# Maxima transposed in four pieces, and two vector operations moved from GpSimd to VectorE, in a windowed-attention and spectral-FFN kernel

## The chip, the cores and the metric

The kernel runs on one core of one Trainium2 chip. The metric is the device time of one execution in microseconds. Every time below comes from the runs of the kernel or from one profiled execution.

## The reference

The input x has 2 x 8192 tokens of 512 features. The layer adds two normalized branches to it:

```python
x = x + layernorm(attn(layernorm(x)))      # 16 heads of 32
x = x + layernorm(ffn(layernorm(x)))
# attn: qkv = x @ w_qkv
#   local:  softmax over a window of 64 keys around each query (-32 .. +31)
#   global: softmax over every 64th key of the sequence (128 keys)
#   (local + global) @ w_out + b_out
# ffn: real(ifft(fft(x) @ w_complex)) + bias
```

The FFN is linear, so the kernel builds one real 512x512 matrix for it.

## The kernel before

Three phases follow each other. The first (to about 1115 us) normalizes x and computes q, k and v; the second builds the FFN's matrix; both are untouched by the change. The third, attention_phase, begins near 1225 us and runs to the end.

Matrix products keep the accuracy of float32 by splitting operands into a high part (float32r, TensorE's fast form) and a low part (the difference): `ot_hi` and `ot_lo` are the two parts of the attention's output, `th` and `tl` those of the normalized x1 before the FFN, and each projection group is three matmuls (line 995).

The third phase works on 32 chunks of 512 tokens and, in each, on 4 groups of 4 heads: 128 steps s. A step has these items:

- `max` 0 to 7: scores with the queries on the partitions, two heads and one tile of 128 queries each, into two of three banks `ps_max` (line 915), plus a mask (line 918). `maxr` 0 to 7 on VectorE (lines 827, 828) takes the largest of the local and of the global part into `mx`. A `max` waits until VectorE has taken the maxima that had its banks.
- `mt`: TensorE turns the 32 columns of `mx` (local or global, 4 heads, 4 tiles) into rows (line 924), ScalarE copies them with the sign changed into `mt` (line 778), and two DMAs write them into rows 97 and 98 of `qs`, the stack of queries, so that the later score matmuls subtract the maximum.
- `loc` 0 to 3, `last`, `glob` 0 to 3: scores with the keys on the partitions (lines 935, 943, 949) into two banks `ps_sc` in turn; `mt` and `tr` use the same two banks. ScalarE exponentiates (lines 759, 766, 772); GpSimd zeroes what lies outside the window with affine selects (lines 705, 708, 711).
- `pvl` 0 to 4, `pvgs`, `pvgo`: values and sums of the exponentials, in matmuls on 32-column tiles of the array, four heads side by side (lines 967, 973, 979).
- `oc`, `sums`, `rglob`, `rloc`, `og`, `ol`, `osum`: the output is copied, the sums are inverted, and both parts are scaled and added. `ot` on ScalarE rounds the result to `ot_hi` (line 791); `otl` on GpSimd forms `ot_lo` (line 723).

When a chunk's four steps are done, its 4 tiles pass through `out` (the output projection), `outa`, `outs` (bias and statistics), `rs0`, `y`, `ya` (first residual), `x1`, `rs1`, `x1n` (second normalization), `tr`, `trl` (transposes at line 1004 and the split), `ffn`, `ffna`, `ffns`, `rs2`, `z`, `za` (second residual), interleaved with later steps. The statistics are a bn_stats and a bn_aggr on VectorE (lines 813, 815); `rstd` on GpSimd adds epsilon (line 694), raises to -1/2 (line 696) and multiplies with the mean (line 698). It runs three times for each of 128 tiles.

The order of the work is written out by hand. Each item has a place in units of which a step has eight; a step's items get 8 s plus the place in the tables MAXIMA, SCORES, VALUES and LATE, a chunk's items 32 (c + 1) + 4 i plus that in OUT_AT, FFN_AT and TAIL. `timeline()` sorts them into ORDER, and every engine walks ORDER and issues its own items, in order, with semaphore waits between engines. SyncE does the same for the loads: the stack of step s + 4 is loaded into the place of that of step s when its last use has been scored (LAST_USE).

Of the kernel before, what the change touches and what calls it, by code (L numbers as in the profile page):

```python
# [20 lines left out]
F32 = mybir.dt.float32  # L21
F32R = mybir.dt.float32r
# [5 lines left out]
P = 128  # L28
# [509 lines left out]
def attention_phase(nc, x, v_d, m_hi, m_lo, wo_hi, wo_lo, xb, yb, p_glob, qk0, stacks, out):  # L538

    with ExitStack() as ctx:  # L540
# [13 lines left out]
        mx = [sb(f"mx{u}", [P, 2, 4, TILES], F32) for u in range(2)]  # L554
        mt = sb("mt", [8 * TILES, P], F32R)
# [45 lines left out]
        def at_least(eng, s, n):  # L601

            if n > 0:
                eng.wait_ge(s, n)

        MAXIMA = (-12.81, -11.26, -10.56, -9.74, -8.61, -7.49, -6.9, -6.1)
        TAKEN = 0.12
        SCORES = (("mt", 0, -4.23), ("loc", 0, -0.65), ("loc", 1, 0.87), ("loc", 2, 1.16), ("loc", 3, 5.18),
                  ("last", 0, 5.77), ("glob", 0, 1.84), ("glob", 1, 2.44), ("glob", 2, 2.81), ("glob", 3, 5.4))
        VALUES = (("pvl", 0, 3.67), ("pvl", 1, 3.73), ("pvl", 2, 6.64), ("pvl", 3, 7.14), ("pvl", 4, 7.63),  # L610
                  ("pvgs", 0, 8.23), ("oc", 0, 8.33), ("sums", 0, 9.08), ("pvgo", 0, 9.82), ("rglob", 0, 9.46),
                  ("og", 0, 9.75), ("rloc", 0, 13.65), ("ol", 0, 14.11), ("osum", 0, 14.12))
        LATE = (("ot", (21.84, 18.21, 19.35, 14.23)), ("otl", (21.91, 22.79, 18.96, 14.23)))
        OUT_AT = ((9.01, 9.05, 10.17, 10.85), (8.33, 9.39, 9.57, 9.91))
        FFN_AT = ((24.77, 24.89, 26.47, 26.72), (24.83, 25.25, 25.81, 25.91))
        TAIL = (("outa", (10.03, 9.93)), ("outs", (11.88, 10.87)), ("rs0", (12.88, 12.9)), ("y", (13.42, 15.19)),
                ("ya", (13.77, 15.33)), ("x1", (15.58, 17.37)), ("rs1", (15.82, 17.46)), ("x1n", (17.75, 18.99)),
                ("tr", (19.4, 19.48)), ("trl", (19.76, 19.98)), ("ffna", (27.15, 27.29)), ("ffns", (27.74, 28.27)),
                ("rs2", (28.11, 28.38)), ("z", (33.81, 35.69)), ("za", (34.37, 35.77)))
# [22 lines left out]
        LAST_USE = max((("loc", 3, 1), ("last", 0, 0), ("glob", 3, 0)), key=lambda use: unit(GROUPS, *use))  # L642
# [8 lines left out]
        with nc.Block() as block:  # L651
            @block.sync
            def _(sp):
# [11 lines left out]
                def item(name, s, i):  # L665
# [8 lines left out]
                    if (name, i) == LAST_USE[:2] and s + GROUPS < STEPS:  # L674

                        sp.wait_ge(sc_scored, unit(s, *LAST_USE) + 1)
                        stacks.load(sp, s // GROUPS + 1, s % GROUPS)
# [376 lines left out]
```

## Time and profile before

| | us |
|---|---|
| median of 3 runs | 3778.02 |
| lowest, highest | 3775.18, 3778.91 |
| profiled execution, its own time | 3778.02 |
| its span, first to last instruction | 3775.7 |

Lines L... are lines of the kernel. A matmul record begins when the matmul starts and lasts until its modelled end, so records overlap; the distance from one start to the next is what a matmul costs when TensorE is never without work. A shape such as `128*32 128x128 f32` is 128 rows by 32 columns of weights, then the streamed operand. PEld is the weight load, which runs beside the matmul before it. A name stands for all its buffers; `qk` is also the local exponentials `p_loc`, `v` the global ones `p_glob`, and `xb` also the buffer `yb`, because they share memory.

### The profile page before, as it was taken

The page shows a single profiled execution, that of the slowest core. Times are in us where ns is not written, and L with a number is a line of the kernel's source. Part 1 is how long each engine was busy: PE and PEld are TensorE (multiplying, and loading weights), DVE is VectorE, ACT ScalarE, POOL GpSimd, SP SyncE. Part 2 cuts the span into 40 slices and gives each one's busy share as a digit, 9 for nine tenths or more (in the row PEclk, how much of TensorE's full clock was granted, in tenths as well). Part 3 has the DMA queues.
Part 4 walks back from the last instruction along what each step waited for, and adds up shares of the span by engine and source line. Part 5 has one row for each costly group of instructions (what it writes and reads, how often), then busy time and mean ns, then how long its engine had stood idle before and what let it go on. Part 6 is the DMA issues. An engine that isn't in the chain of part 4 may idle for free.

```text
span 3775.7 us, 77146 instructions
## 1 busy us (share of the span) xinstructions
PE 3697.7 (98%) x28480; PEld 2682.5 (71%) x28480; DVE 2319.9 (61%) x5331; ACT 1587.6 (42%) x3094; POOL 1928.3 (51%) x3087
## 2 busy tenths in 40 slices
PE   8999999999999899999999999999999999999997
PEld 6888888888874566666666666666666666666675
DVE  4333333333323567777777777777777777777774
ACT  3222222222220344555555555555555555555554
POOL 0000000000000367777777777777777777777777
PEclk9999999999999899999999999999999999999999
DMA  4554455445556456666666666666666666666651
GB/s 154 191 200 169 165 200 191 166 176 200 184 204 155 96 129 152 151 140 142 144 148 145 139 148 153 151 140 141 144 149 145 139 149 149 152 140 140 144 119 40
DMA packets 421938, 574.34 MB, mean 152 GB/s; under 512 B 41688, under 2 KB 186216, under 8 KB 421624
## 3 DMA queue, kind: packets, MB, share of 16 engines
q1 hardware_dynamic: 413080, 567.94, 57.1%
q8 instruction: 194, 3.18, 0.4%
q10 hardware_dynamic: 8256, 2.16, 0.2%
q14 instruction: 120, 0.98, 0.1%
q0 software_dynamic: 288, 0.08, 0.0%
HBM read 364.74 MB, written 203.23 MB: 150 GB/s over the span
## 4 chain that ended last, share of the span: by engine, by line
PE 62%; POOL 1%; ACTq 1%; ACT 0%; DVE 0%; issue 0%; POOLq 0%
PE ps_misc L995 19%; PE ps_max L915 10%; PE ps_sc L935 6%; PE ps_o L967 6%; PE ps_max L918 5%; PE ps_s L967 4%; PE ps_sc L949 4%; PE ps_o L979 3%; PE ps_s L973 3%; PE ps_sc L1004 1%; ACTq L782 1%; PE ps_sc L924 1%; PE ps_sc L943 1%; ACT qk L759 0%; POOL rsb L696 0%
## 5 line engine op out<-in xcount | busy, mean ns | idle before, releaser
L827 DVE TENSOR_REDUCE mx<-ps_max 128x2 f32<-128x256 f32 (+1 forms) x1365 | 485.0, 355 | 489.8 <-PE ps_max L918 466.7
L759 ACT ACTIVATE qk<-ps_sc 128x384 f32<-128x384 f32 (+1 forms) x1024 | 418.9, 461 | 666.0 <-PE ps_sc L935 663.3
L828 DVE TENSOR_REDUCE mx<-ps_max 128x2 f32<-128x384 f32 (+1 forms) x1365 | 612.6, 449 | 0.0
L915 PE MATMUL ps_max<-ks,qs 97*128 97x384 f32 x2048 | 569.1, 357 | 15.1 <-DVE mx L828 13.1
L915 PEld LDWEIGHTS ps_max<-ks,qs 97*128 97x128 f32 x2048 | 368.6, 192 | 180.9 <-DVE mx L828 127.1
L705 POOL TENSOR_SCALAR_AFFINE_SELECT qk<-qk 128x512 f32<-128x512 f32 (+1 forms) x512 | 298.5, 583 | 282.6 <-ACT qk L759 282.5
L371 PE MATMUL po<-ht_hi,w_hi 128*128 128x512 f32 x1024 | 405.6, 396 | 1.5 <-ACT ht_hi L248 1.5
L371 PE MATMUL po<-ht_hi,w_lo 128*128 128x512 f32 x1024 | 400.3, 391 | 0.0
L371 PE MATMUL po<-ht_lo,w_hi 128*128 128x512 f32 x1024 | 399.8, 390 | 0.0
L772 ACT ACTIVATE v<-ps_sc 128x512 f32<-128x512 f32 x512 | 298.2, 596 | 152.4 <-PE ps_sc L949 150.2
L918 PE MATMUL ps_max<-mask,ident_b 128*128 128x192 bf16 x2048 | 352.9, 254 | 0.0
L708 POOL TENSOR_SCALAR_AFFINE_SELECT qk<-qk 128x512 f32<-128x512 f32 x512 | 324.9, 635 | 35.1
L750 ACT ACTIVATE xb<-xb,nmb,rsb 128x512 f32<-128x512 f32 x384 | 311.2, 811 | 72.8 <-POOL nmb L698 72.8
L935 PE MATMUL ps_sc<-qs,ks 99*128 99x192 f32 (+1 forms) x2048 | 333.3, 285 | 0.0
L935 PEld LDWEIGHTS ps_sc<-qs,ks 99*128 99x128 f32 x2048 | 279.7, 192 | 50.5 <-issue 39.1
L813 DVE BATCH_NORM_STATS2 bnb<-xb 128x6 f32<-128x512 f32 x384 | 262.5, 684 | 3.2 <-POOL xb L731 2.9
L967 PE MATMUL ps_o<-qk,vw 128*32 128x192 f32 (+1 forms) x4096 | 254.9, 321 | 0.0
L967 PE MATMUL ps_s<-qk,ones 128*32 128x192 f32 (+1 forms) x4096 | 248.5, 315 | 0.0
L918 PEld LDWEIGHTS ps_max<-mask,ident_b 128*128 128x128 bf16 x2048 | 120.3, 100 | 163.8 <-issue 162.7
L696 POOL TENSOR_TENSOR rsb<-veb,mhalf_b 128x1 f32<-128x1 f32 x384 | 218.5, 569 | 31.9
L995 PE MATMUL ps_misc<-wo_hi,ot_hi 128*128 128x512 f32 x512 | 227.0, 443 | 5.5 <-POOL ot_lo L723 4.0
L334 DVE TENSOR_TENSOR o_lo<-po,o_hi 128x512 fp32r<-128x512 f32 x128 | 88.5, 692 | 233.1 <-ACT o_hi L260 233.1
(114 smaller groups left out, 7507.5 us busy)
## 6 DMA issues: line engine op xcount, KB each, us to landing
ks<-k_hi_d SPq DMA_DIRECT2D x256, 288.0 KB
qs<-q_hi_d SPq DMA_DIRECT2D x256, 256.0 KB
ks<-k_lo_d SPq DMA_DIRECT2D x128, 288.0 KB
xb<-in_L_attn_x SPq DMA_DIRECT2D x132, 256.0 KB, 3.5
q_lo_d<-o_lo SPq DMA_DIRECT2D x32, 1024.0 KB, 8.7
k_lo_d<-o_lo SPq DMA_DIRECT2D x32, 1024.0 KB, 10.1
qs<-q_lo_d SPq DMA_DIRECT2D x128, 256.0 KB
vw<-v_d SPq DMA_DIRECT2D x128, 256.0 KB, 2.9
```

What stands on the lines that cost most here:

```text
L371: last = nc.tensor.matmul(po[o % 6][:], wa[:, k, o * P:(o + 1) * P], ha[u][:, k, :], start=start, stop=stop)
L705: pool.affine_select(early, early, [[0, 4], [1, WIN if i == 0 else P]], ALU.is_ge, 0.0, base=WIN - 1 if i == 0 else -1, channel_multiplier ...
L708: pool.affine_select(late, late, [[0, 4], [-1, P]], ALU.is_ge, 0.0, base=0, channel_multiplier=1).then_inc(loc_masked, 1)
L750: nc.scalar.activation(dst, src, ACT.Identity, scale=rs[k][:, i:i + 1], bias=nm[k][:, i:i + 1]).then_inc(ln_done[k], 1)
L759: nc.scalar.activation(p_loc[:, i, 2 * hp:2 * hp + 2, lo:MW], ps_sc[n % 2][:, 0:2 * MW].rearrange("p (h n) -> p h n", h=2)[:, :, lo:MW], A ...
L827: nc.vector.tensor_reduce(mx[s % 2][:, 1, h:h + n, tile], ps_max[:, b:b + n, MW:MW + NGLOB], axis=AX.X, op=ALU.max)
L828: last = nc.vector.tensor_reduce(mx[s % 2][:, 0, h:h + n, tile], ps_max[:, b:b + n, 0:MW], axis=AX.X, op=ALU.max)
L915: nc.tensor.matmul(ps_max[:, b, 0:2 * MW], qs[g][0:ROWS_MAX, h, tile * P:(tile + 1) * P], both_keys(g, h, tile), start=True, stop=True)
L918: last = nc.tensor.matmul(ps_max[:, b, 0:MW], ident_b[:], mask[:], start=False, stop=True, skip_group_check=True)
L935: last = nc.tensor.matmul(ps_sc[n % 2][:, (h + 1) * MW - w:(h + 1) * MW], ks[g][0:ROWS_EXP, 2 * hp + h, i * P:(i + 1) * P], qs[g][0:ROWS_E ...
L967: last = nc.tensor.matmul(dst[h * DH:(h + 1) * DH, x0:x0 + w], lhs, rhs, start=i == 0, stop=i == 4 and dst is ps_o, skip_group_check=True)
L995: last = nc.tensor.matmul(ps_misc[:], pick(a), w[:, k, :], start=k == 0 and n == 0, stop=k == KT - 1 and n == 2)
```

## The change

- `mx` is laid out tile by tile, and `mt` transposes each tile's 8 columns by itself, into 8 rows of 512; the copy is 8x512 rather than 32x128, and each of the two DMAs moves 4 rows of 512 rather than 16 rows of 128.
- Adding epsilon moves from GpSimd to VectorE, behind bn_aggr: three times a tile.
- `otl`, the subtraction that forms `ot_lo`, moves from GpSimd to VectorE.
- The reload of a stack is issued at the last global unit instead of at the last of three candidates.
- All places of the tables change, and with them the order on every engine.

```diff
--- before.py
+++ after.py
@@ -551,8 +551,8 @@
         vl = [sb(f"vl{g}", [WIN, P], F32) for g in range(GROUPS)]
         vg = [sb(f"vg{g}", [P, P], F32) for g in range(GROUPS)]
         p_last = sb("p_last", [WIN, 4, WIN], F32)
-        mx = [sb(f"mx{u}", [P, 2, 4, TILES], F32) for u in range(2)]
-        mt = sb("mt", [8 * TILES, P], F32R)
+        mx = [sb(f"mx{u}", [P, TILES, 2, 4], F32) for u in range(2)]
+        mt = sb("mt", [8, CHUNK], F32R)
         s_t = sb("s_t", [P, CHUNK], F32)
         s_inv = sb("s_inv", [P, 2, CHUNK // DH], F32)
         r_loc, r_glob = sb("r_loc", [P, CHUNK], F32), sb("r_glob", [P, CHUNK], F32)
@@ -603,20 +603,20 @@
             if n > 0:
                 eng.wait_ge(s, n)
 
-        MAXIMA = (-12.81, -11.26, -10.56, -9.74, -8.61, -7.49, -6.9, -6.1)
-        TAKEN = 0.12
-        SCORES = (("mt", 0, -4.23), ("loc", 0, -0.65), ("loc", 1, 0.87), ("loc", 2, 1.16), ("loc", 3, 5.18),
-                  ("last", 0, 5.77), ("glob", 0, 1.84), ("glob", 1, 2.44), ("glob", 2, 2.81), ("glob", 3, 5.4))
-        VALUES = (("pvl", 0, 3.67), ("pvl", 1, 3.73), ("pvl", 2, 6.64), ("pvl", 3, 7.14), ("pvl", 4, 7.63),
-                  ("pvgs", 0, 8.23), ("oc", 0, 8.33), ("sums", 0, 9.08), ("pvgo", 0, 9.82), ("rglob", 0, 9.46),
-                  ("og", 0, 9.75), ("rloc", 0, 13.65), ("ol", 0, 14.11), ("osum", 0, 14.12))
-        LATE = (("ot", (21.84, 18.21, 19.35, 14.23)), ("otl", (21.91, 22.79, 18.96, 14.23)))
-        OUT_AT = ((9.01, 9.05, 10.17, 10.85), (8.33, 9.39, 9.57, 9.91))
-        FFN_AT = ((24.77, 24.89, 26.47, 26.72), (24.83, 25.25, 25.81, 25.91))
-        TAIL = (("outa", (10.03, 9.93)), ("outs", (11.88, 10.87)), ("rs0", (12.88, 12.9)), ("y", (13.42, 15.19)),
-                ("ya", (13.77, 15.33)), ("x1", (15.58, 17.37)), ("rs1", (15.82, 17.46)), ("x1n", (17.75, 18.99)),
-                ("tr", (19.4, 19.48)), ("trl", (19.76, 19.98)), ("ffna", (27.15, 27.29)), ("ffns", (27.74, 28.27)),
-                ("rs2", (28.11, 28.38)), ("z", (33.81, 35.69)), ("za", (34.37, 35.77)))
+        MAXIMA = (-12.74, -11.34, -10.05, -8.92, -8.37, -7.44, -6.8, -5.47)
+        TAKEN = 0.43
+        SCORES = (("mt", 0, -4.04), ("loc", 0, -1.0), ("loc", 1, 0.69), ("loc", 2, 2.56), ("loc", 3, 5.24),
+                  ("last", 0, 5.98), ("glob", 0, 1.15), ("glob", 1, 3.17), ("glob", 2, 4.64), ("glob", 3, 6.09))
+        VALUES = (("pvl", 0, 4.1), ("pvl", 1, 4.42), ("pvl", 2, 7.39), ("pvl", 3, 7.62), ("pvl", 4, 8.26),
+                  ("pvgs", 0, 8.35), ("oc", 0, 8.81), ("sums", 0, 9.34), ("pvgo", 0, 10.43), ("rglob", 0, 9.8),
+                  ("og", 0, 11.13), ("rloc", 0, 14.06), ("ol", 0, 14.59), ("osum", 0, 14.81))
+        LATE = (("ot", (23.21, 16.3, 16.55, 15.74)), ("otl", (24.05, 24.15, 16.93, 16.73)))
+        OUT_AT = ((8.78, 10.27, 10.9, 11.85), (9.34, 10.68, 10.86, 10.9))
+        FFN_AT = ((24.59, 24.98, 25.6, 26.92), (25.19, 25.66, 26.62, 26.94))
+        TAIL = (("outa", (12.23, 11.51)), ("outs", (12.68, 12.76)), ("rs0", (13.23, 13.75)), ("y", (13.81, 15.65)),
+                ("ya", (13.94, 16.46)), ("x1", (14.4, 17.99)), ("rs1", (16.26, 18.44)), ("x1n", (17.11, 20.07)),
+                ("tr", (19.35, 20.07)), ("trl", (19.77, 20.44)), ("ffna", (27.9, 26.74)), ("ffns", (28.67, 27.98)),
+                ("rs2", (31.14, 28.26)), ("z", (34.74, 31.74)), ("za", (36.94, 36.09)))
 
         def timeline():
 
@@ -639,7 +639,6 @@
         UNITS = [(*it, hp) for it in ORDER if it[0] in ("loc", "glob", "last", "mt", "tr") for hp in range(1 + (it[0] == "loc"))]
         UNIT_AT = {u: n for n, u in enumerate(UNITS)}
         unit = lambda s, name, i, hp=0: UNIT_AT[name, s, i, hp]
-        LAST_USE = max((("loc", 3, 1), ("last", 0, 0), ("glob", 3, 0)), key=lambda use: unit(GROUPS, *use))
         MISC = [it for it in ORDER if it[0] in ("out", "ffn") and it[2] % KT == 0]
         MISC_BEFORE = dict(zip(MISC[1:], MISC[:-1]))
 
@@ -671,9 +670,9 @@
 
                         sp.wait_ge(pvgo_done, s + 1)
                         load_values(s // GROUPS + 1, s % GROUPS)
-                    if (name, i) == LAST_USE[:2] and s + GROUPS < STEPS:
-
-                        sp.wait_ge(sc_scored, unit(s, *LAST_USE) + 1)
+                    if name == "glob" and i == 3 and s + GROUPS < STEPS:
+
+                        sp.wait_ge(sc_scored, unit(s, "glob", 3) + 1)
                         stacks.load(sp, s // GROUPS + 1, s % GROUPS)
                     if name == "za":
                         sp.wait_ge(z_done, s * TILES + i + 1)
@@ -690,8 +689,6 @@
                 def rstd(k, c, i):
 
                     n = c * TILES + i + 1
-                    pool.wait_ge(aggr_done[k], n)
-                    pool.tensor_scalar(ve[k][:, i:i + 1], mv[k][:, i, 1:2], EPS, None, ALU.add).then_inc(ve_done[k], 1)
                     pool.wait_ge(ve_done[k], n)
                     pool.tensor_tensor(rs[k][:, i:i + 1], ve[k][:, i:i + 1], mhalf[:], ALU.pow).then_inc(rs_done[k], 1)
                     pool.wait_ge(rs_done[k], n)
@@ -718,10 +715,6 @@
                         pool.wait_ge(og_done, s + 1)
                         pool.wait_ge(ol_done, s + 1)
                         pool.tensor_tensor(o_loc[s % 2][:], o_loc[s % 2][:], o_glob[:], ALU.add).then_inc(o_sum, 1)
-                    if name == "otl":
-                        pool.wait_ge(oth_done, s + 1)
-                        pool.tensor_tensor(ot_lo[:, s % GROUPS, :], o_loc[s % 2][:], ot_hi[:, s % GROUPS, :].bitcast(F32),
-                                           ALU.subtract).then_inc(otl_done, 1)
                     n = s * TILES + i + 1
                     if name == "rs0":
                         rstd(0, s, i)
@@ -775,12 +768,12 @@
                         act.wait_ge(sc_scored, n + 1)
                         if s > 0:
                             act.wait_ge(m_loaded[(s - 1) % GROUPS], 32 * ((s - 1) // GROUPS + 1))
-                        nc.scalar.activation(mt[:], ps_sc[n % 2][0:8 * TILES, 0:P], ACT.Copy, scale=-1.0).then_inc(sc_exped, 1)
+                        nc.scalar.activation(mt[:], ps_sc[n % 2][0:8, :], ACT.Copy, scale=-1.0).then_inc(sc_exped, 1)
                         act.wait_ge(sc_exped, n + 1)
                         q = qs[s % GROUPS]
                         for r in range(2):
-                            act.dma_start(q[ROWS_MAX + r:ROWS_MAX + r + 1, :, :].bitcast(F32).rearrange("o h (t n) -> o (h t) n", t=TILES),
-                                          mt[4 * TILES * r:4 * TILES * (r + 1), :].bitcast(F32)).then_inc(m_loaded[s % GROUPS], 16)
+                            act.dma_start(q[ROWS_MAX + r:ROWS_MAX + r + 1, :, :].bitcast(F32),
+                                          mt[4 * r:4 * r + 4, :].bitcast(F32)).then_inc(m_loaded[s % GROUPS], 16)
                     if name == "oc":
                         act.wait_ge(pvl_done, 5 * s + 5)
                         at_least(act, otl_done, s - 1)
@@ -813,6 +806,8 @@
                     nc.vector.bn_stats(bn[k][:, i, :], src).then_inc(bn_done[k], 1)
                     dve.wait_ge(bn_done[k], n)
                     nc.vector.bn_aggr(mv[k][:, i, :], bn[k][:, i, :]).then_inc(aggr_done[k], 1)
+                    dve.wait_ge(aggr_done[k], n)
+                    nc.vector.tensor_scalar(ve[k][:, i:i + 1], mv[k][:, i, 1:2], EPS, None, ALU.add).then_inc(ve_done[k], 1)
 
                 def item(name, s, i):
                     if name == "maxr":
@@ -824,8 +819,8 @@
                         dve.wait_ge(max_scored, u + 1)
                         near = high - low == 1
                         for b, h, n in ((low, 2 * pair, 2),) if near else ((low, 2 * pair, 1), (high, 2 * pair + 1, 1)):
-                            nc.vector.tensor_reduce(mx[s % 2][:, 1, h:h + n, tile], ps_max[:, b:b + n, MW:MW + NGLOB], axis=AX.X, op=ALU.max)
-                            last = nc.vector.tensor_reduce(mx[s % 2][:, 0, h:h + n, tile], ps_max[:, b:b + n, 0:MW], axis=AX.X, op=ALU.max)
+                            nc.vector.tensor_reduce(mx[s % 2][:, tile, 1, h:h + n], ps_max[:, b:b + n, MW:MW + NGLOB], axis=AX.X, op=ALU.max)
+                            last = nc.vector.tensor_reduce(mx[s % 2][:, tile, 0, h:h + n], ps_max[:, b:b + n, 0:MW], axis=AX.X, op=ALU.max)
                         last.then_inc(max_taken, 1)
                     if name == "sums":
                         dve.wait_ge(pvgs_done, s + 1)
@@ -846,6 +841,10 @@
                         dve.wait_ge(sums_step, 4 * s + 3)
                         at_least(dve, o_sum, s)
                         nc.vector.tensor_tensor(o_glob[:], ps_o[:], r_glob[:], ALU.mult).then_inc(og_done, 1)
+                    if name == "otl":
+                        dve.wait_ge(oth_done, s + 1)
+                        nc.vector.tensor_tensor(ot_lo[:, s % GROUPS, :], o_loc[s % 2][:], ot_hi[:, s % GROUPS, :].bitcast(F32),
+                                                ALU.subtract).then_inc(otl_done, 1)
                     n = s * TILES + i + 1
                     if name == "outa":
                         dve.wait_ge(out_mm, n)
@@ -921,8 +920,10 @@
                         n = unit(s, "mt", 0)
                         bank_free(n)
                         pe.wait_ge(max_taken, 8 * s + 8)
-                        nc.tensor.transpose(ps_sc[n % 2][0:8 * TILES, 0:P], mx[s % 2][:].rearrange("p a h t -> p (a h t)"),
-                                            ident[:]).then_inc(sc_scored, 1)
+                        for t in range(TILES):
+                            last = nc.tensor.transpose(ps_sc[n % 2][0:8, t * P:(t + 1) * P],
+                                                       mx[s % 2][:, t, :, :].rearrange("p a h -> p (a h)"), ident[:])
+                        last.then_inc(sc_scored, 1)
                     if name == "loc":
                         if i == 0:
                             pe.wait_ge(m_loaded[g], 32 * (s // GROUPS + 1))
```

Sorting the tables gives TensorE's order for one steady step s in which ffn items lie (+1 and +2 mark items of the steps s + 1 and s + 2, -1 those of s - 1):

```
before: pvgs-1 max5+1 ffn loc1 ffn max6+1 loc2 pvgo-1 glob0 max7+1 glob1 ffn ffn glob2 max0+2
        pvl0 pvl1 mt+1 max1+2 ffn loc3 ffn glob3 max2+2 last ffn ffn max3+2 pvl2 pvl3 loc0+1 max4+2 pvl4
after:  pvgs-1 max5+1 ffn loc1 ffn glob0 max6+1 ffn pvgo-1 max7+1 loc2 ffn glob1 max0+2 mt+1
        pvl0 pvl1 glob2 max1+2 ffn loc3 ffn max2+2 last glob3 ffn ffn loc0+1 max3+2 pvl2 pvl3 max4+2 pvl4
```

## Rows read from the trace of the kernel before

**Rows 1.** The page, part 1: busy us, share of the span, instructions, of each engine.
```profile
PE 3697.7 (98%) x28480; PEld 2682.5 (71%) x28480; DVE 2319.9 (61%) x5331; ACT 1587.6 (42%) x3094; POOL 1928.3 (51%) x3087
```
**Rows 2.** Busy time by window, 1500 to 3500 us; columns in the first line.
```profile
core 0: us, PE busy (x) PEld busy (x) DVE busy (x) ACT busy (x) POOL busy (x), PEclk, DMA share, GB/s
1500.00:3500.00 2000.00, 1995.22 (x18730) 1385.91 (x18726) 1509.19 (x3661) 1035.32 (x2072) 1513.27 (x2384) 1.00 0.63 145
```
**Rows 3.** Waits, 1500 to 3500 us: who <- for whom: us, times, longest.
```profile
PEld ps_max L915 <- DVE mx L828: 87.2, 104, 0.8
...
PE ps_sc L949 <- ACT qk L759: 4.8, 10, 0.8
```
**Rows 4.** Line 924 from 1371 us on: ns min/median/max, first and last start.
```profile
L924 PE MATMUL ps_sc<-ident,mx x121: 283/285/288, 1371.8 to 3691.9; 128*32 128x128 f32 x121
```
**Rows 5.** TensorE's timeline, 2512 to 2515 us: start, us, line, operation, count.
```profile
2512.55 0.34 PE L918 MATMUL ps_max<-mask,ident_b 128*128 128x192 bf16 x2
...
2513.06 0.40 PE L967 MATMUL ps_s<-qk,ones 128*32 128x128 f32 x8
...
2514.04 0.28 PE L924 MATMUL ps_sc<-ident,mx 128*32 128x128 f32 x1
...
2514.40 0.39 PE L995 MATMUL ps_misc<-wo_hi,ot_lo 128*128 128x512 f32 x1
2514.63 0.39 PE L995 MATMUL ps_misc<-wo_lo,ot_hi 128*128 128x512 f32 x1
```
**Rows 6.** TensorE's timeline, 2502 to 2522 us, seven pieces of it.
```profile
2502.31 0.66 PE L935 MATMUL ps_sc<-qs,ks 99*128 99x128 f32 x4
...
2505.43 0.67 PE L935 MATMUL ps_sc<-qs,ks 99*128 99x192 f32 x4
...
2508.43 1.06 PE L979 MATMUL ps_o<-v,vg 128*32 128x512 f32 x8
2509.42 0.50 PE L949 MATMUL ps_sc<-qs,ks 99*128 99x512 f32 x1
2509.76 0.52 PE L915 MATMUL ps_max<-ks,qs 97*128 97x384 f32 x2
...
2518.07 0.37 PE L943 MATMUL ps_sc<-qs,ks 99*64 99x64 f32 x4
...
2521.12 0.66 PE L935 MATMUL ps_sc<-qs,ks 99*128 99x128 f32 x4
```
**Rows 7.** TensorE's timeline, 2531 to 2533 us, with transposes of x1.
```profile
2531.36 0.34 PE L918 MATMUL ps_max<-mask,ident_b 128*128 128x192 bf16 x2
2531.54 0.60 PE L1004 MATMUL ps_sc<-ident,xb 128*128 128x128 f32 x4
...
2532.31 0.40 PE L967 MATMUL ps_s<-qk,ones 128*32 128x128 f32 x8
```
**Rows 8.** Groups by line and shape, 1500 to 3500 us, TensorE: busy us, mean ns.
```profile
L1004 PE MATMUL ps_sc<-ident,xb 128*128 128x128 f32 x416 | 62.5, 273 | 0.0
L943 PE MATMUL ps_sc<-qs,ks 99*64 99x64 f32 x412 | 40.8, 222 | 0.0
L924 PE MATMUL ps_sc<-ident,mx 128*32 128x128 f32 x103 | 29.4, 285 | 0.0
```
**Rows 9.** ScalarE's 128x512 copy, the maxima's DMAs, VectorE's subtraction before 1240 us.
```profile
L800 ACT ACTIVATE th<-ps_sc 128x512 fp32r<-128x512 f32 x104 | 61.9, 595 | 30.5 <-PE ps_sc L1004 27.5
...
2514.66 1.15 ACTq L782 DMA_DIRECT2D qs<-mt  x2
...
DMA to landing us min/median/max: 1.8/1.9/3.6
...
L280 DVE TENSOR_TENSOR w_lo<-o_v,w_hi 128x512 fp32r<-128x512 f32 x12 | 7.7, 683 | 0.0
```
**Rows 10.** Groups by line and shape, 3693 to 3776 us, GpSimd.
```profile
L723 POOL TENSOR_TENSOR ot_lo<-o_loc,ot_hi 128x512 fp32r<-128x512 f32 x4 | 5.1, 1276 | 0.7 <-ACT ot_hi L791 0.7
...
L694 POOL TENSOR_SCALAR veb<-mvb 128x1 f32<-128x1 f32 x21 | 4.7, 222 | 13.2 <-DVE mvb L815 12.1
```

## The prediction

> **What bounds the kernel now.** I read the page first: TensorE is busy 98% of the span, no other engine over 61% [rows 1]. Then the stretch 1500 to 3500 us, where all steps are alike: TensorE 1995.22 of 2000 us at full granted clock, VectorE 1509.19, ScalarE 1035.32, GpSimd 1513.27 [rows 2]. Then who waits in it: TensorE's matmuls waited 4.8 us in all; its weight loads idled 87.2 us behind VectorE, but under running matmuls, since the matmuls' own line is so short [rows 3]. So the order of matmuls runs without holes, and a step costs the sum of TensorE's distances from start to start. The transposes of the maxima mark the steps: 121 from 1371.8 to 3691.9 us [rows 4], 2320.1 / 120 = 19.33 us a step. Seven more steps lie before, and after 3692 us comes a last stretch of 84 us in which nothing is left but the last chunk's chain through all engines.
>
> The consequence: work taken from GpSimd or given to VectorE moves the time only if it makes or removes holes on TensorE, or lies in the last 84 us. Work given to TensorE costs its full pitch.
>
> **Maxima: one transpose becomes four.** Today each step has one, of 32 weight columns, that streams the identity's 128 columns. After the change it has four of 8 weight columns, each streaming those 128 columns: three instructions more. What is one worth?
>
> Today's stands behind a block of matmuls on 32-column tiles. With it, the next matmul's successor starts 0.36 us after the transpose (2514.04 to 2514.40), where the pitch of such matmuls is 0.23 (2514.40 to 2514.63): 0.13 over [rows 5]. Without one, the first full-width matmul of that length behind a block takes 0.34 us (2509.42 to 2509.76): 0.11 over [rows 6]. So today's transpose costs about 0.02 us net; it fills a gap that is there anyway.
>
> The new order puts the four between a maximum unit (or a projection) and such a block. For that place the trace has the four transposes of x1: from the mask matmuls at 2531.36 to the block's second group at 2532.31 is 0.95 us [rows 7]; without transposes it is 2512.55 to 2513.06, 0.51 us [rows 5]. Four cost 0.44 us, 0.11 each. They load 128 weight columns, the new ones 8. Is 0.11 the load or the stream? Today's transpose with 32 weight columns has a record of 285 ns, longer than one with 128 (273) [rows 8]: a narrow load did not make it short. I take the stream as the limit, 0.11 each. Bounds: from below 0.05, the pitch of four matmuls of 64 weight and 64 moving columns, (0.37 - 0.222) / 3 [rows 6, 8]; from above 0.13, what today's adds in its place [rows 5].
>
> Per step: 0.44 - 0.02 = 0.42 us (0.18 to 0.50). Times 121: 51 us (22 to 60). In the seven early steps I count half, 1.5 us. Sum 52.
>
> The Trainium skill, "TensorE: Matmul & The Clock Gate", speaks for the lower end. Under Terms it calls transpose mode four times faster for FP32; under LDWEIGHTS the load's time goes by weight columns; under "Back-to-back issue gap" a matmul takes N/2.4 + 2.5 ns, 56 ns for 128 columns. An estimate by that page is 4 x 0.056 - 0.02 = 0.20 us a step, 25 us instead of 52. The record of 285 ns leans against it, the rows don't exclude it.
>
> **Their copy and DMAs.** ScalarE's copy becomes 8x512, the free length of the 595 ns copy [rows 9]; at most 0.6 us more a step on an engine that is busy 52%. It holds one of two score banks, whose next user is two units on. From today's transpose (2514.04) to the first score unit that needs the maxima (2521.12) are 7.1 us [rows 5, 6]; 0.3 transpose, 0.6 copy, 1.15 issue of both DMAs and 1.9 landing [rows 9] are 4.0 of them, with the three new transposes 4.3. 2.8 us stay as cover: 0. The DMAs move the same bytes in longer rows; whatever that gives or takes lies under the same cover, and each step would pay only an excess over it.
>
> **ot_lo and the epsilon go to VectorE.** GpSimd loses 1.28 us and 3 x 0.22 us a step [rows 10]. VectorE gains ot_lo, 683 ns (a subtraction of the same shape and kinds in the first phase [rows 9]), and three 128x1 adds, between nothing and GpSimd's own 0.22; I take 0.15. Its load goes from 1509.19 / 2000 x 19.33 = 14.6 us a step to 14.6 + 0.68 + 0.45 = 15.7 of 19.75: 80%. Behind these in its queue stand the maxima, which free the three maximum banks, and o_glob, which frees the output bank; TensorE waits for both. The tightest place I found in the new order is one step in four: ot_lo, tl, ot_lo between maxima 4 and 5, 3 x 0.68 = 2.0 us. TensorE meanwhile has the transposes of x1 (0.44), global sums (0.99, as the eight at 2508.43 [rows 6]) and two projection groups (6 x 0.23 = 1.4), 2.8 us and some shorter units. It fits with 0.8 us to spare. For the places I did not walk I allow 0.05 us a step, a choice: 6 us.
>
> **The order.** The rest of the table moves items. In both orders a step has four boundaries from 32-column blocks to full-width work, five from the mask to full-width work and three from a maximum into a block, so their prices (0.11 for the first kind) cancel: 0, give or take 0.02 x 121 = 2 us. The reload of a stack waits for the last global unit rather than the last of three; it is needed three steps (58 us) later: 0. The new order of elements in mx changes only a stride: 0.
>
> **The end.** After 3693 us GpSimd has 5.1 us of ot_lo and 4.7 us of epsilon adds [rows 10]. With half of it on the path and VectorE paying 4 x 0.68 + 21 x 0.15 where it was idle, half again on the path: 4.9 - 2.9, rounded up for the shorter handoffs to 3 us gained; bounds 0 and 9.8.
>
> **Sum.** The profiled execution took 3778.02 us, which is also the median of the runs; its span is 3775.7, so 2.3 lie around it. 3778.0 + 52 + 6 - 3 = 3833.
>
> **The rivals.**
> A, the forecast: 3833, its own range 3818 to 3849.
> B, narrow transposes are cheap: at 0.05 each 22 + 6 - 3, a time of 3803. For it: four score matmuls with 128 weight columns last 0.66 us at 128 moving columns and 0.67 at 192 [rows 6], so there the load sets the pitch, and a load of 8 columns would free it. Against it: the 285 ns.
> C, VectorE comes late: an ot_lo that is held up pushes a maximum past TensorE's need. A GpSimd operation of that shape lasts 1.28 us [rows 10]; met halfway it costs 0.64, at every second step 0.3 us a step, 0.3 x 121 = 36 us in place of the 6: 3863. It decides where the delay exceeds the 0.8 us of the tight place.
> The Trainium skill, "SBUF — State Buffer", section "SBUF: two separate sides", states such a hold: a VectorE operation with two SBUF inputs and a GpSimd operation that reads SBUF exclude each other for the whole instruction. ot_lo has two; the attention phase of before has no such VectorE operation to show it.
> D, the other side: GpSimd's relief in the last 84 us saves all 9.8 us, and the four transposes vanish in the boundary they stand at: 3778.0 - 0.02 x 121 - 9.8 = 3766. It decides below (9.8 / 121 + 0.02) / 4 = 0.025 us a transpose, where no row lies; around that the change is within 0.2%.
>
> **Chances.** A 0.54, B 0.17, C 0.20, D 0.04, around D's turning point 0.05. The range reaches from just below B to above C: 3800 to 3872. A measurement of this kernel tells a change from none at about 0.2% (7.6 us): faster 0.04, same 0.05, slower 0.91.
>
> **What the changed profile would show.** The maxima's transposes four a step, at distances of about 0.11 (A) or 0.05 (B); the step at 19.8 us; TensorE's matmul waits some us in 2000 (A), or tens of us released by VectorE (C); ot_lo on VectorE at 0.68 us, longer if it is held up; the stretch after the last transpose shorter than 84 us. I am wrong if the four run under their boundary's cover, or if the new order leaves holes away from the place that I walked.

## The result, and the profile after

The kernel after the change takes 3883.27 us (median of 4 runs, 3881.31 to 3886.45) against 3778.21 for the kernel before, run beside it (median of 4, 3775.18 to 3778.91): 1.028 times as long, interval 1.0263 to 1.0299. That is slower, as forecast, but by 105 us instead of 55, and 11 us above the range. The profiled execution took 3880.91 us, its span is 3878.9.

The page's first part (columns as in [rows 1]), then the busy time from 1500 to 3500 us (as in [rows 2]):

```profile
PE 3786.2 (98%) x28864; PEld 2720.3 (70%) x28864; DVE 2488.1 (64%) x5843; ACT 1616.7 (42%) x3094; POOL 1716.1 (44%) x2575
```
The window:

```profile
1500.00:3500.00 2000.00, 1981.00 (x18188) 1355.60 (x18184) 1571.42 (x3892) 1010.37 (x1980) 1282.98 (x1881) 1.00 0.61 139
```
TensorE has 14 us less of busy time in 2000 than in [rows 2], at the same full clock. VectorE is at 79% (the forecast said 80%). The maxima's transposes, over the whole kernel (ns min/median/max, first and last start):

```profile
L924 PE MATMUL ps_sc<-ident,mx x512: 270/272/421, 1242.5 to 3792.9; 128*8 128x128 f32 x171
```
512 in 128 steps, four a step, as in the diff. Cut at the first transpose of steps 0, 8 and 127, the two spans are made of:

| us | before | after | difference |
|---|---|---|---|
| steps 0 to 7 | 150.2 | 145.3 | -4.9 |
| steps 8 to 126, 119 steps | 119 x 19.323 | 119 x 20.208 | +105.3 |
| from step 127's transpose to the end | 83.8 | 86.3 | +2.5 |

The steady step is where the time went: 0.885 us each, where the sum had 0.42 + 0.05. To see which item has it I took, for steps 16 to 111, TensorE's distance from each item's first start to the next item's, in the order quoted ahead of the prediction:

| us a step | before | after |
|---|---|---|
| `mt` | 0.041 | 0.529 |
| `loc3` | 0.467 | 0.875 |
| `loc1` | 0.467 | 0.522 |
| 8 projection groups | 6.000 | 5.972 |
| the rest | 12.355 | 12.321 |
| sum | 19.330 | 20.219 |

`mt` has 0.49 more, `loc3` 0.41 more. Nothing in the change touches `loc3`'s work. The waits from 1500 to 3500 us (us in total, times, longest) say what it stands for:

```profile
PEld ps_max L914 <- DVE mx L823: 175.8, 230, 0.8
...
PEld ps_sc L936 <- ACT v L765: 31.7, 85, 0.7
...
PE ps_sc L936 <- ACT v L765: 17.0, 76, 0.5
...
PE ps_misc L996 <- DVE ot_lo L846: 0.2, 1, 0.2
```
The first line has the largest sum, but no matmul line belongs to it: a weight load's idle under running matmuls, as in [rows 3]. The second and third belong together and are real: `loc`'s matmuls wait for the exponential of a global unit (L765). The timeline of after round one such wait:

```profile
2519.75 0.60 PE L924 MATMUL ps_sc<-ident,mx 128*8 128x128 f32 x4
...
2520.45 0.81 ACT L743 ACTIVATE xb<-xb,nmb,rsb 128x512 f32<-128x512 f32 x1
...
2521.15 0.57 ACT L771 ACTIVATE mt<-ps_sc 8x512 fp32r<-8x512 f32 x1
...
2521.51 0.50 PE L950 MATMUL ps_sc<-qs,ks 99*128 99x512 f32 x1
...
2521.75 1.20 ACTq L775 DMA_DIRECT2D qs<-mt  x2
...
2523.05 0.60 ACT L765 ACTIVATE v<-ps_sc 128x512 f32<-128x512 f32 x1 [1.32 <-issue]
2523.12 0.36 PE L936 MATMUL ps_sc<-qs,ks 99*128 99x192 f32 x2
...
2523.70 0.30 PEld L936 LDWEIGHTS ps_sc<-qs,ks 99*128 99x128 f32 x2 [0.39 <-ACT v L765]
2523.70 0.47 PE L936 MATMUL ps_sc<-qs,ks 99*128 99x192 f32 x2 [0.22 <-ACT v L765]
```
Read it from the bottom. `loc3` is two units; the second needs the bank that `glob2` (L950) filled at 2521.51 and finished about 2522. Its exponential begins at 2523.05 only, as ScalarE has first a norm (L743, in this step), then the copy of the maxima, and then 1.20 us of issuing their two DMAs (ACTq). TensorE stands until the exponential is done at 2523.65. The two units start 0.58 us apart; in before the whole of `loc3` takes 0.47. The idle time in brackets is smaller than the loss, as a matmul's record reaches over the starts of its successors.

### The profile page after: what moved, and what is told of

Same layout as the page of the kernel before. It is cut to its first block, busy times and chain, and to the rows that moved or that the text cites. A ratio compares the mean times of both kernels' runs of the same rounds, so it can differ in the third digit from the quotient of the medians.

```text
span 3878.9 us, 77914 instructions
## 1 busy us (share of the span) xinstructions
PE 3786.2 (98%) x28864; PEld 2720.3 (70%) x28864; DVE 2488.1 (64%) x5843; ACT 1616.7 (42%) x3094; POOL 1716.1 (44%) x2575
## 4 chain that ended last, share of the span: by engine, by line
PE 58%; ACT 5%; ACTq 3%; issue 2%; DVE 1%; POOL 0%; POOLq 0%; DVEq 0%
PE ps_misc L996 18%; PE ps_max L914 11%; PE ps_sc L936 6%; PE ps_max L917 4%; PE ps_o L968 4%; PE ps_o L980 3%; PE ps_s L974 3%; PE ps_sc L950 3%; PE ps_s L968 3%; ACTq L775 3%; ACT v L765 2%; PE ps_sc L1005 1%; ACT xb L743 1%; ACT mt L771 1%; PE ps_sc L924 1%
## 5 line engine op out<-in xcount | busy, mean ns | idle before, releaser
L752 ACT ACTIVATE qk<-ps_sc 128x384 f32<-128x384 f32 (+1 forms) x1024 | 431.8, 463 | 611.7 <-PE ps_sc L936 603.3
L702 POOL TENSOR_SCALAR_AFFINE_SELECT qk<-qk 128x512 f32<-128x512 f32 (+1 forms) x512 | 310.4, 606 | 839.1 <-ACT qk L752 835.4
L914 PE MATMUL ps_max<-ks,qs 97*128 97x384 f32 x2048 | 586.2, 366 | 10.2 <-DVE mx L823 8.2
L914 PEld LDWEIGHTS ps_max<-ks,qs 97*128 97x128 f32 x2048 | 352.2, 191 | 298.8 <-DVE mx L823 236.2
L765 ACT ACTIVATE v<-ps_sc 128x512 f32<-128x512 f32 x512 | 306.2, 598 | 422.5 <-PE ps_o L980 229.2
L936 PE MATMUL ps_sc<-qs,ks 99*128 99x192 f32 (+1 forms) x2048 | 360.4, 288 | 24.2 <-ACT v L765 22.4
L936 PEld LDWEIGHTS ps_sc<-qs,ks 99*128 99x128 f32 x2048 | 306.3, 191 | 70.7 <-ACT v L765 41.8
L743 ACT ACTIVATE xb<-xb,nmb,rsb 128x512 f32<-128x512 f32 x384 | 312.6, 814 | 27.5 <-POOL nmb L695 27.5
L693 POOL TENSOR_TENSOR rsb<-veb,mhalf_b 128x1 f32<-128x1 f32 x384 | 224.7, 585 | 60.8 <-DVE veb L810 60.8
L950 PE MATMUL ps_sc<-qs,ks 99*128 99x512 f32 x512 | 229.0, 447 | 3.4 <-ACT qk L752 3.4
```

Source lines behind the costliest of these rows:

```text
L743: nc.scalar.activation(dst, src, ACT.Identity, scale=rs[k][:, i:i + 1], bias=nm[k][:, i:i + 1]).then_inc(ln_done[k], 1)
L752: nc.scalar.activation(p_loc[:, i, 2 * hp:2 * hp + 2, lo:MW], ps_sc[n % 2][:, 0:2 * MW].rearrange("p (h n) -> p h n", h=2)[:, :, lo:MW], A ...
L765: nc.scalar.activation(p_glob[:, i, :], ps_sc[n % 2][:], ACT.Exp, scale=SCALE).then_inc(sc_exped, 1)
L914: nc.tensor.matmul(ps_max[:, b, 0:2 * MW], qs[g][0:ROWS_MAX, h, tile * P:(tile + 1) * P], both_keys(g, h, tile), start=True, stop=True)
L936: last = nc.tensor.matmul(ps_sc[n % 2][:, (h + 1) * MW - w:(h + 1) * MW], ks[g][0:ROWS_EXP, 2 * hp + h, i * P:(i + 1) * P], qs[g][0:ROWS_E ...
L950: nc.tensor.matmul(ps_sc[n % 2][:], ks[g][0:ROWS_EXP, i, SPAN:KROW], qs[g][0:ROWS_EXP, i, :], start=True, stop=True).then_inc(sc_scored, 1)
```

## Experiments: one part at a time, and one cure

In the expectations S is the theory just told (score banks and ScalarE's queue), V that VectorE comes late, W that the maxima's new way is dearer in itself. The runs were made in three batches, each beside runs of before, whose median was 3776.51, 3775.4 and 3776.1 us; the ratios and intervals are against those.

**New places alone** (`tables_only`): MAXIMA to TAIL of after, all else of before, so that `ot_lo` and epsilon stay on GpSimd.

> The kernel before with the changed kernel's tables of places and nothing else: one transpose, the 32x128 copy, ot_lo and epsilon on GpSimd. Theory S (ScalarE's queue): in the new order the exponential of global unit 2 stands behind the copy of the maxima and the issue of their two DMAs, and TensorE's second pair of score unit 3 waits for it; the changed trace has 0.43 us a step of this. Here the copy is 0.3 us shorter, so about 0.15 us a step should stay, and the one transpose at 0.11 us in its new place instead of 0.02 adds 11 us: 3778 + 18 + 11 = about 3807. Theory V (VectorE comes late with ot_lo and epsilon): no hole, 3789. Theory W (the four transposes and the wide copy alone make the holes): 3789.

Measured 4030.61, 1.0674 (1.0656 to 1.0691). All theories missed it. TensorE's waits, 1500 to 3500 us:

```profile
PE ps_misc L995 <- POOL ot_lo L723: 91.5, 24, 3.9
PE ps_sc L935 <- ACT v L772: 10.4, 30, 1.0
```
The new places have the output projection near `ot_lo`; GpSimd delivers it up to 3.9 us late. So the new order needs the move of `otl`, and the total says nothing for or against S. The second line does: `loc3` takes 0.789 us here against 0.467 in before, with VectorE's work as in before and one transpose. So this hole comes with the new order, and neither V nor W accounts for it.

**Four transposes alone** (`mt4_only`): before, with

```diff
-mx = [sb(f"mx{u}", [P, 2, 4, TILES], F32) for u in range(2)]
-mt = sb("mt", [8 * TILES, P], F32R)
+mx = [sb(f"mx{u}", [P, TILES, 2, 4], F32) for u in range(2)]
+mt = sb("mt", [8, CHUNK], F32R)
...
+for t in range(TILES):
+    last = nc.tensor.transpose(ps_sc[n % 2][0:8, t * P:(t + 1) * P], mx[s % 2][:, t, :, :]...)
```
and the copy, DMAs and maxima that go with it, in the old order.

> The kernel before with the four transposes, the 8x512 copy and the longer DMA rows, in the old order and with ot_lo and epsilon on GpSimd. Three more instructions at 0.11 us are 0.33 us a step, 40 us. Theory S: the old order has no exponential of a unit whose bank is soon needed behind the DMAs, so nothing more: about 3818. Theory V: 3818. Theory W: 40 us and another 50 of holes, about 3868.

Measured 3854.79, 1.0207 (1.0190 to 1.0224), 78 us. S had 3818 and W 3868, so S missed by 37 us: the hole is there in the old order too, one place on:

```profile
2514.35 0.59 ACT L778 ACTIVATE mt<-ps_sc 8x512 fp32r<-8x512 f32 x1 [0.93 <-PE ps_sc L925]
2514.97 1.20 ACTq L782 DMA_DIRECT2D qs<-mt  x2
...
2515.42 0.59 PE L937 MATMUL ps_sc<-qs,ks 99*128 99x192 f32 x4
...
2516.56 0.87 ACT L759 ACTIVATE qk<-ps_sc 128x384 f32<-128x384 f32 x2 [1.62 <-PE ps_sc L937]
...
2517.11 0.50 PE L951 MATMUL ps_sc<-qs,ks 99*128 99x512 f32 x1 [0.37 <-ACT qk L759]
```
Here the exponentials of `loc3` stand behind copy and issue, and `glob3` (L951) waits. What the change adds is the copy: 0.57 to 0.59 us at 8x512, against 0.27 at 32x128 (min/median/max 266/267/268 in the last kernel of this section). By start distances `mt` has 0.315 us a step more, the projection groups and `glob3` together 0.27 (32 us), and the first eight steps 6.4 us in all.

**VectorE's new work alone** (`dve_only`, `otl_only`, `ve_only`), at the old places:

```diff
# POOL, removed in otl_only and dve_only; the same on DVE
-pool.tensor_tensor(ot_lo[:, s % GROUPS, :], o_loc[s % 2][:], ot_hi[...], ALU.subtract)
+nc.vector.tensor_tensor(ot_lo[:, s % GROUPS, :], o_loc[s % 2][:], ot_hi[...], ALU.subtract)
# removed in ve_only and dve_only
-pool.tensor_scalar(ve[k][:, i:i + 1], mv[k][:, i, 1:2], EPS, None, ALU.add)
+nc.vector.tensor_scalar(ve[k][:, i:i + 1], mv[k][:, i, 1:2], EPS, None, ALU.add)
```

> The kernel before with ot_lo and epsilon on VectorE, in the old order, one transpose. Theory S: within 0.2% of before, 3772 to 3784. Theory V: holes on TensorE behind the maxima, 30 to 50 us, 3808 to 3828. Theory W: as S.

> The kernel before with only ot_lo on VectorE, in its old place of the table; epsilon stays on GpSimd. With both moved the time was 4074.6. Theory H (ot_lo stands at the head of VectorE's queue before ot_hi is there, or is held up by a running GpSimd operation, and the maxima behind it come late): nearly all of it, 4040 to 4080. Theory E (the epsilon adds, which tie the statistics to VectorE's queue, do it): 3776 to 3790.

> The kernel before with only the three epsilon adds of a tile moved to VectorE, old order, ot_lo on GpSimd. Forecast's step: VectorE pays 0.15 us each under cover, GpSimd is relieved of 0.22: within 0.2%, 3770 to 3782. Rival: a GpSimd queue that reaches its power operation earlier or later shifts everything behind it, 10 us or more slower.

Measured: `dve_only` 4074.64, 1.0795 (1.0777 to 1.0813), a miss of every theory; `otl_only` 4092.16, 1.0848 (1.0829 to 1.0866), 12 us above what theory H had; `ve_only` 3775.49, 0.9996 (0.9987 to 1.0005), as forecast. It is `ot_lo` alone. The waits of `otl_only`, 1500 to 3500 us, then its timeline at one of them:

```profile
DVE ot_lo L847 <- ACT ot_hi L787: 150.6, 69, 3.5
...
PE ps_max L915 <- DVE mx L824: 135.6, 69, 2.5
```
The timeline:

```profile
2528.14 0.63 ACT L787 ACTIVATE ot_hi<-o_loc 128x512 fp32r<-128x512 f32 x1 [0.46 <-PE ps_misc L995]
...
2528.70 1.27 POOL L727 TENSOR_TENSOR xb<-xb 128x512 f32<-128x512 f32 x1
...
2528.80 2.95 DVE L847 TENSOR_TENSOR ot_lo<-o_loc,ot_hi 128x512 fp32r<-128x512 f32 x1 [0.94 <-ACT ot_hi L787]
...
2529.93 1.26 POOL L716 TENSOR_TENSOR o_loc<-o_loc,r_loc 128x512 f32<-128x512 f32 x1
...
2533.20 0.44 PE L915 MATMUL ps_max<-ks,qs 97*128 97x384 f32 x1 [2.37 <-DVE mx L824]
```
VectorE stands 0.94 us for `ot_hi`; then `ot_lo`, an operation of 0.68 us, lasts 2.95. Two GpSimd operations lie in it back to back, 2528.70 to 2531.19, and it ends 0.56 us after them. The maxima queued behind come 2.4 us late, and with them TensorE. That is rival C, on VectorE's tight places of the old order.

**The same, later in the queue** (`otl_late`):

```diff
-LATE = (("ot", (21.84, 18.21, 19.35, 14.23)), ("otl", (21.91, 22.79, 18.96, 14.23)))
+LATE = (("ot", (21.84, 18.21, 19.35, 14.23)), ("otl", (24.05, 23.3, 20.9, 16.2)))
```

> The run with ot_lo on VectorE in the old order (4092.2), with ot_lo's four places moved behind the point where ot_hi is there: 24.05, 23.3, 20.9 and 16.2 instead of 21.91, 22.79, 18.96 and 14.23. Theory H1 (what costs is VectorE standing at the wait for ot_hi with the maxima behind it): most goes, 3776 to 3810. Theory H2 (what costs is that a running GpSimd operation holds up ot_lo on VectorE, wherever it stands): above 3900.

Measured 3776.03, 0.9999 (0.9989 to 1.0008). Four numbers take back 316 us (H1). In its trace VectorE no longer stands for `ot_hi`, and no `ot_lo` is longer than 1.81 us. On VectorE `ot_lo` costs nothing measurable at these places; the cost of `otl_only` was the place. How much of it was the wait for `ot_hi` and how much GpSimd's two operations is not separated, as the new places end nearly all of both.

**`glob2` ahead of `mt`** (`after_glob2`): after, with `("glob", 2, 4.64)` made `("glob", 2, 3.9)`, which puts the exponential ahead of the copy.

> The changed kernel with one place of the table moved: global unit 2 stands at 3.9, ahead of the transposes of the maxima, instead of at 4.64, so its exponential is ahead of the copy and the DMA issues on ScalarE. Theory S: the 0.43 us a step behind score unit 3 go, about 50 us: 3833. Theories V and W: as the changed kernel, 3883, give or take 8.

Measured 3913.45, 1.0365 (1.0348 to 1.0382), slower than after, 80 us above S's number. The hole at `loc3` is gone (0.875 to 0.467 us), and a larger one is at `glob2` (0.338 to 0.878), since now `glob2` and `mt` ask for the two banks one behind the other. It is largest (1.70 us) in the one step of four where `tr` stands just ahead of them, and `mt` waits for the copy of `tr`'s bank (`th`):

```profile
PEld ps_sc L924 <- ACT th L793: 59.6, 49, 1.5
PE ps_sc L924 <- ACT th L793: 29.3, 24, 1.2
```
That the hole at `loc3` goes agrees with S; the total does not, because the cure makes another hole.

**The issue taken off ScalarE** (`after_sp_issue`, `mt4_sp_issue`): SyncE issues the two DMAs, once the copy is done.

```diff
 # SyncE
+if name == "mt":
+    sp.wait_ge(sc_exped, unit(s, "mt", 0) + 1)
+    q = qs[s % GROUPS]
+    for r in range(2):
+        sp.dma_start(q[ROWS_MAX + r:ROWS_MAX + r + 1, :, :]..., mt[4 * r:4 * r + 4, :]...)
 # ScalarE: its wait for the copy and its two act.dma_start are gone
```

> The changed kernel, same tables, with the two DMAs of the maxima issued by SyncE instead of ScalarE. Theory S (ScalarE's queue: copy and 1.2 us of DMA issue stand ahead of the exponential that frees the bank of score unit 3's second pair): the holes of 0.4 us a step go, 3883 - 50 = about 3835. Theory W (the wide copy alone, or a norm next to it, is what delays): at most 10 us better, 3873 to 3883. Theory V (VectorE late): unchanged, 3883.

> The kernel before with the four transposes and the 8x512 copy, old order, DMAs of the maxima issued by SyncE. The run with ScalarE's issue took 3854.8, 78 us over before; three transposes at 0.11 us account for 40, a hole ahead of global unit 3 in its trace for 35. Theory S: that hole goes, 3776 + 40 = about 3818. If the 78 us are all the transposes' own price (0.2 us each), nothing changes: 3855.

Measured 3849.79, 1.0199 (1.0182 to 1.0216), 33 us less than after (31 with each against before beside it), and 3796.6, 1.0057 (1.0040 to 1.0074), 58 us less than `mt4_only`. The second is 21 us below S's 3818, because the issue costs something in before too, as the last run of this section shows. In `after_sp_issue` `loc3` is 0.551 us instead of 0.875, and the other items but `loc1` (0.558) stay within 0.01. It misses its number by 15 us: I had counted the whole hole to the queue (10 us too much), and `loc1` is 0.036 us a step dearer than in after (4 us). In two steps of four, where no projection group stands between `max1` and `loc3`, 0.17 us of it stays:

```profile
2546.19 0.50 PE L951 MATMUL ps_sc<-qs,ks 99*128 99x512 f32 x1
...
2546.73 0.60 ACT L771 ACTIVATE v<-ps_sc 128x512 f32<-128x512 f32 x1 [1.06 <-PE ps_sc L951]
...
2547.00 0.84 PE L937 MATMUL ps_sc<-qs,ks 99*128 99x192 f32 x4
```
ScalarE was idle and took the exponential at once, 2546.73 to 2547.33; the four matmuls still spread over 0.84 us rather than 0.66, as `glob2` and `loc3` lie only 0.8 us apart in the new order. So of the 0.408 us 0.324 are ScalarE's queue and 0.084 the short distance.

**One transpose in the new order** (`after_mt1`, `after_mt1_sp`): after, with the layout, transpose, copy and DMAs of `mt` as in before; the second with SyncE's issue as well.

> The changed kernel, its tables and engines, with one transpose of 32 columns, the 32x128 copy and the short DMA rows. Three transposes at 0.11 us give back 40 us. Theory S: the copy is 0.3 us shorter, so 0.3 of the 0.4 us a step of holes go as well, 3883 - 40 - 36 = about 3807. Theory V or a hole that comes from the order alone: 3843.

> The changed kernel with one transpose and narrow copy, and the DMAs of the maxima issued by SyncE. If the transposes' price and the holes add: from the run with the issue alone (3849.8) three transposes at 0.326 us a step less, 3810. If the hole behind score unit 3 is one hole with two causes, the same 3810 from there, and only 24 under the run with one transpose (3834.1). What stays over before would be the new order's other places and VectorE's: about 35.

Measured 3834.1, 1.0159 (1.0142 to 1.0176), and 3818.85, 1.0111 (1.0095 to 1.0126). `mt` falls from 0.529 to 0.203 us: three transposes are 0.326 us of that item, 0.109 each. `loc3` falls only to 0.776: a copy that is 0.3 us shorter takes 0.1 of the hole. That is why S's number for `after_mt1` was 27 us low; V's was nearer, though no row shows VectorE as what is late there. With SyncE's issue it falls to 0.551, as with four transposes: what is left there is the short distance, not the copy. `after_mt1_sp` is 9 us above its 3810. In one step of four `pvl1` takes 1.00 us in both runs instead of 0.76 (0.061 a step, 7 us), as `glob2` now comes too early for its bank:

```profile
PE ps_sc L949 <- ACT mt L777: 4.3, 25, 0.2
```
The three transposes fill that hole, so net they cost 0.26 us a step in the new order (19.922 - 19.663), not 0.33.

**Before, with SyncE's issue** (`before_sp_issue`), the version the experiments pointed to:

> The kernel before with the two DMAs of the maxima issued by SyncE, nothing else. Theory S: with four transposes this issue gave 3796.6, with 19.54 us a step; one transpose instead of four takes 0.315 us a step off, so 3796.6 - 38 = about 3759, 0.45% under before. If the old order has no hole that the issue makes (TensorE waited 4.8 us in 2000), only the first eight steps gain their 6 us: about 3770.

Measured 3756.8 (3756.25 to 3759.24, 5 runs), 0.9949 (0.9935 to 0.9962): faster than both kernels. Busy time 1500 to 3500 us:

```profile
1500.00:3500.00 2000.00, 2000.00 (x18846) 1396.52 (x18838) 1516.32 (x3679) 1038.85 (x2081) 1520.93 (x2393) 1.00 0.64 146
```
TensorE's 4.8 us of [rows 3] are gone, the steady step is 19.208 us instead of 19.323 (119 x 0.115 = 14 us), and steps 0 to 7 take 143.7 instead of 150.2. S's number was 3759. `mt4_sp_issue` against this kernel gives the price of the three transposes in the old order without the issue: 19.545 - 19.216 = 0.33 us a step, summed over the items as in the table of the result.

## Why the prediction was wrong

**The failed step** is "It holds one of two score banks, whose next user is two units on. [...] 2.8 us stay as cover: 0". The cover that I checked is that of the maxima: `loc0` needs them 7.1 us after the transpose, and no matmul waited for them in after. The line holds a second resource, ScalarE's queue. Behind copy and issue, 0.57 + 1.20 us, stands the exponential of `glob2`, which the new order put right there; it frees the bank of `loc3`'s second unit. I named what the DMAs feed and not what is queued behind their issue. Measured: 0.408 us a step at `loc3`, times 119 = 49 us, of which the queue has 0.324 (39 us) and the short way from `glob2` to `loc3` 0.084 (10 us). SyncE's issue takes 33 us of the total back. The rows of before held a sign of it that I read past: TensorE's 4.8 us behind ScalarE's exponential [rows 3]. That "the order of matmuls runs without holes" was not quite so, as `before_sp_issue` takes 0.115 us a step out by moving the issue alone. The prediction did name this way of being wrong, holes away from the place that it walked, but gave it no price.

**The transposes.** "0.11 each" held: 0.109 in the item `mt` (`after` against `after_mt1`), 0.105 to 0.11 (`mt4_sp_issue` against `before_sp_issue`). Rival B's 0.05 is out: transposes with eight weight columns are no closer together than those of x1 with 128 (0.11 [rows 5, 7]). The Trainium skill, "TensorE: Matmul & The Clock Gate", section "Back-to-back issue gap", gives 56 ns for an isolated matmul of 128 columns, which the prediction took, and about 81 ns in a stream of weight loads and matmuls. The traces of float32 transposes here do not agree with either: 109 ns, and the measurement decides. The record of after is 272 ns whatever the start distance, as that of x1's transposes [rows 8].

**The order.** All items but `mt`, `loc3` and `loc1` differ by -0.062 us together (7 us in 119 steps, where I had allowed 2), with single ones up to 0.11 either way (`glob0` -0.110, `max7` +0.106). `mt` itself has +0.488: three transposes at 0.109, and 0.16 because the one that was there before costs 0.20 in its new place (`after_mt1`) and 0.04 in its old one. Together that is 0.43, where I had 0.42, but by luck: `mt` was 0.07 too cheap in my sum, and the order took as much back. The reload of a stack was not tried by itself; in the new order the last of its three old candidates is the last global unit, so that edit changes nothing there.

**VectorE.** The 6 us for unwalked places, a choice without a row behind it, came out about right: the loss is at `loc1` in one step of four (0.73 us instead of 0.51, 0.055 a step, 6.5 us in all). The timeline of after there:

```profile
2551.05 1.28 POOL L731 TENSOR_TENSOR xb<-xb 128x512 f32<-128x512 f32 x1
...
2551.41 1.47 DVE L846 TENSOR_TENSOR ot_lo<-o_loc,ot_hi 128x512 fp32r<-128x512 f32 x1
...
2552.28 1.00 POOL L693 TENSOR_TENSOR rsb<-veb,mhalf_b 128x1 f32<-128x1 f32 x1
...
2553.02 0.47 PE L996 MATMUL ps_misc<-wo_hi,ot_hi 128*128 128x512 f32 x1
```
`ot_lo` started under a GpSimd operation that ends at 2552.33, finished 0.55 us after it, and the projection that needs it came 0.2 us late. So the hold of rival C is in the kernel, at a sixth of its price: 6.5 us and not 36. What it delays is a projection and not a maximum, as C had it. The time near C's 3863 has another cause, and the two are told apart by the lines of the waits: no matmul of after waited for maxima. An epsilon add on VectorE takes 0.15 us, as taken.

**The ends.** The last stretch is 86.3 us, not 3 us shorter than 83.8. In single profiles it is 81.9 in `ve_only` and 82.6 in `dve_only`, but 85.1 in `otl_late`, and with the new places 86.0 to 96.4 (`after_mt1` 86.0, `after_mt1_sp` 89.2, `tables_only` 96.4); which place does it I did not isolate. The first eight steps gave 4.9 us where I had 1.5 against. The transposes alone make them longer (156.6 in `mt4_only`), and so do the new places without the move of `otl` (154.0 in `tables_only`). Part of it is TensorE's clock: its mean in these steps is 0.89 in before, 0.91 in after and 0.87 in `mt4_only`. What changes the clock there stays open.

**The sum again**, from the forecast: 3833.0 + 48.6 (`loc3`) + 5.5 (last stretch) - 6.4 (first steps) = 3880.7, and the profiled execution took 3880.9. The transposes and the allowance, 57 us of the forecast, come out as 119 x (0.885 - 0.408) = 57, with the luck just told. The two terms at the ends nearly cancel, which is luck too.

## What to carry to other kernels

When a wait or a transfer is issued from an engine that also computes, walk that engine's own queue: what stands behind the copy and the issue, and whose buffer that frees. Check each resource that a line holds by itself; cover on one (the maxima were 2.8 us early) says nothing about the other (a bank 0.4 us late). A small wait in the profile of before may be the sign of such a queue: 4.8 us in 2000 was worth 19 us in the whole kernel. A place in a handwritten order belongs to the durations that it was made for: four numbers of `otl` were worth 316 us, and a table moved without its partner cost 254.

## What the runs showed of the hardware

- Issuing two small DMAs takes ScalarE 1.20 us of its queue, 0.58 for each, more than an exponential of 128x512 (0.60). SyncE, which computes nothing here, takes as long (0.58 to 0.61 each in `after_sp_issue`). The Trainium skill, "DMA: Bandwidth & Descriptors", section "Issuing engines are not separate DMA queues", says that starting DMAs from several engines saves only the sequencer's time for it, usually small beside the DMA. Here it was not small: 1.20 us beside a landing of 1.9 [rows 9], and moving it was worth 0.5% to 1.5% of the time.
- A copy from a score bank to SBUF went by its free length in the three shapes here: 8x512 takes 0.57 us and 128x512 takes 0.60 [rows 9], but 32x128 takes 0.27, with as many elements as 8x512.
- `ot_lo` on VectorE, with two SBUF inputs, was held up by GpSimd's 128x512 operations: 0.68 us became 1.47 under one and 2.95 under two, and it ended 0.55 us after the last of them. The other way round, GpSimd's L693 (median 0.55 us in after) took 1.00 where it started under a running `ot_lo`. The traces agree here with the Trainium skill, "SBUF — State Buffer", section "SBUF: two separate sides", that the pair of ports is held for a whole instruction. Two things they show besides: a second GpSimd operation can go ahead of the VectorE one that already waits, and 60 of the 128 `ot_lo` of after that started in the last 0.12 to 0.34 us of an L693 (128x1) still took 0.68.
- TensorE's granted clock fell from its upper to its lower level behind a wait for maxima (2.30 us without a matmul, to 2576.21). Busy time by window of `otl_only`, PEclk third from the end:

```profile
2572.00:2576.00 4.00, 1.92 (x33) 1.22 (x25) 1.46 (x5) 1.87 (x4) 2.51 (x4) 1.00 1.07 212
2576.00:2580.00 4.00, 3.79 (x28) 1.46 (x29) 2.43 (x6) 0.60 (x1) 2.26 (x4) 0.51 1.10 220
2580.00:2584.00 4.00, 4.00 (x14) 3.20 (x14) 1.87 (x4) 0.87 (x2) 1.54 (x3) 0.50 0.23 84
2584.00:2588.00 4.00, 4.00 (x22) 2.37 (x21) 2.26 (x6) 1.80 (x4) 1.04 (x2) 0.71 0.00 0
```
In the first window TensorE idled more than half the time; from 2576 to beyond 2584 us it ran at the lower level, 1.2 GHz. Part of what `otl_only`, `dve_only` and `tables_only` lost is this, and not the waits themselves: their mean clock from 1500 to 3500 us was 0.95 to 0.96. As an estimate for `otl_only`, 0.95 is a tenth of the time at the lower level, and half of that, at most about 130 of the 316 us in its 2600 us of steady steps, is lost to the clock. The 0.4 us holes of after left the clock at 1.00.
